# A table of turns for TensorE, another order within a chunk, and a last chunk made ready in halves

## What was changed

A table (TURNS) gives, for each chunk from 3 to 15, which add_parts, which sums and which tower step stand ahead of its form stage; before, a formula gave them. Only the first six pairs of chunks (0 to 11) are summed in pairs, and chunks 12 to 15 each alone; before, it was seven pairs and two single ones. From chunk 7 on, VectorE and ScalarE save chunk c-1 ahead of preparing chunk c. Within a chunk the fields and squares form first, then far, then near, each behind its own wait; VectorE makes the far products before the near ones. The last chunk is made ready and formed in two halves of four groups of gathered rows. The order of fields and squares in bank 3 alternates sides, and side_of addresses the saved copies to match. Last, the dense part of the last tower step stands ahead of the last add_parts.

```diff
--- before.py
+++ after.py
@@ -44,7 +44,8 @@
 SLOTS = 2
 
 X2 = 2 * X
-NP = NC // 2
+NP = (T - 1) * CT // 2
+NA = NP + CT
 KEPT = CT
 
 HPB = BANK // J
@@ -134,7 +135,12 @@
 
         near_bank = [psum[:, n, :].rearrange("p (g q h) -> p h g q", q=TWO, h=F) for n in range(2)]
         far_bank = psum[:, 2, :].rearrange("p (x h) -> p h x", h=HALF)
-        wide_bank = psum[:, 3, :].rearrange("p (x r f) -> p r f x", r=F // F4, f=F4)
+        wide_bank = psum[:, 3, :].rearrange("p (n q r f) -> p r f n q", q=Q, r=F // F4, f=F4)
+
+        def side_of(sums, side):
+
+            return sums.rearrange("p f (n s q) -> p s f n q", s=QPC, q=Q)[:, side]
+
         ps_parts = psum[:, 4, 0:2 * J].rearrange("p (k j) -> p k j", k=2)
         ps_x = psum[:, 5, 0:2 * P].rearrange("p (k x) -> p k x", k=2)
         ps_h1 = psum[:, 6, :].rearrange("p (m x) -> p m x", m=M1)
@@ -183,7 +189,9 @@
         rows_turned = sem("rows_turned")
         stems_ready = sem("stems_ready")
         blocks_ready = sem("blocks_ready")
+        far_products_ready = sem("far_products_ready")
         products_ready = sem("products_ready")
+        gathered_last = sem("gathered_last")
         w0_turned = sem("w0_turned")
         w0_t_saved = sem("w0_t_saved")
         w0_packed = sem("w0_packed")
@@ -232,6 +240,32 @@
         FAR_AT, SQUARE_AT, NEAR_AT = NN, NN + NF, NN + NF + SQUARED // HPB
         STARTS = [start_row[:, :, f] for f in range(F)]
 
+
+
+        TURNS = {
+            3: (None, [(0, 0)], None),
+            4: (None, [(0, 1)], None),
+            5: (0, [(1, 0)], None),
+            6: (None, [(1, 1)], None),
+            7: (1, [(2, 0)], (0, 0)),
+            8: (None, [(2, 1)], (0, 1)),
+            9: (2, [(3, 0), (3, 1)], (0, 2)),
+            10: (3, [(4, 0)], (1, 0)),
+            11: (None, [(4, 1)], (1, 1)),
+            12: (4, [(5, 0), (5, 1)], (1, 2)),
+            13: (5, [(6, 0), (6, 1)], (2, 0)),
+            14: (6, [(7, 0), (7, 1)], (2, 1)),
+            15: (7, [(8, 0), (8, 1)], (2, 2)),
+        }
+
+        LATE = 7
+
+        def parts_of(c):
+
+            if c < NC - 1:
+                return [(c, 0, GC)]
+            return [(c, 0, QUAD), (c + 1, QUAD, GC)]
+
         def v_bank(n):
             return 4 + n % 3
 
@@ -282,7 +316,8 @@
                     g = c * GC + j
                     pool.indirect_dma_start(rows[:, c % CT, j * D:(j + 1) * D], None, table,
                                             bass.IndirectOffsetOnAxis(idx[:, g:g + 1], 0)
-                                            ).then_inc(gathered[c % CT], 16)
+                                            ).then_inc(gathered_last if c == NC - 1 and j >= QUAD
+                                                       else gathered[c % CT], 16)
 
         @block.vector
         def _(dve):
@@ -399,35 +434,47 @@
                 v = v_near[:, k * HPB:(k + 1) * HPB, :].rearrange("p h j -> p (h j)")
                 nc.vector.tensor_tensor(v, v, psum[:, v_bank(NEAR_AT + k), :], ALU.add).then_inc(v_added, 1)
 
-            def turn_rows(c):
-
-                dve.wait_ge(gathered[c % CT], (c // CT + 1) * GC * 16)
-                if c >= SLOTS:
+            def turn_rows(c, first, end):
+
+                if end < GC:
+                    dve.wait_ge(gathered[c % CT], (c // CT * GC + end) * 16)
+                elif first:
+                    dve.wait_ge(gathered_last, (end - first) * 16)
+                else:
+                    dve.wait_ge(gathered[c % CT], (c // CT + 1) * GC * 16)
+                if c >= SLOTS and not first:
                     dve.wait_ge(products_ready, c - SLOTS + 1)
                     dve.wait_ge(blocks_ready, c - SLOTS + 1)
                     dve.wait_ge(near_formed, c - SLOTS + 1)
-                nc.vector.transpose(stems[:, c % SLOTS, :, 0:F], rows[:, c % CT, :]).then_inc(stems_ready, 1)
-                nc.vector.transpose(turned[c % SLOTS], rows[:, c % CT, :]).then_inc(rows_turned, 1)
-
-            def form_products(c):
-
-                dve.wait_ge(rows_turned, c + 1)
-                dve.wait_ge(stems_ready, c + 1)
-                own = pairs[:, c % SLOTS, :, :]
-                by_quarter = turned[c % SLOTS].rearrange("p (g u f) -> p g u f", g=GC, u=4)
-                fields = stems[:, c % SLOTS, :, 0:F].rearrange("p g (u f) -> p g u f", u=4)
-                for s in range(1, F4):
-                    n, start = F4 - s, near_row(s, 0, 0)
-                    nc.vector.tensor_tensor(own[:, :, start:start + 4 * n].rearrange("p g (u i) -> p g u i", u=4),
-                                            by_quarter[:, :, :, 0:n], fields[:, :, :, s:F4], ALU.mult)
-                shape = [P, GC, F4, F4]
+                own = rows[:, c % CT, first * D:end * D]
+                nc.vector.transpose(stems[:, c % SLOTS, first:end, 0:F], own).then_inc(stems_ready, 1)
+                nc.vector.transpose(turned[c % SLOTS][:, first * F:end * F], own).then_inc(rows_turned, 1)
+
+            def form_products(c, n, first, end):
+
+                dve.wait_ge(rows_turned, n + 1)
+                dve.wait_ge(stems_ready, n + 1)
+                own = pairs[:, c % SLOTS, first:end, :]
+                by_quarter = turned[c % SLOTS][:, first * F:end * F].rearrange("p (g u f) -> p g u f", u=4, f=F4)
+                fields = stems[:, c % SLOTS, first:end, 0:F].rearrange("p g (u f) -> p g u f", u=4)
+                shape = [P, end - first, F4, F4]
                 for half in range(2):
                     start = NEAR + half * SQ
                     last = nc.vector.tensor_tensor(
                         own[:, :, start:start + SQ].rearrange("p g (i j) -> p g i j", i=F4),
                         by_quarter[:, :, 2 * half, :].unsqueeze(3).to_broadcast(shape),
                         fields[:, :, 2 * half + 1, :].unsqueeze(2).to_broadcast(shape), ALU.mult)
+                last.then_inc(far_products_ready, 1)
+                for s in range(1, F4):
+                    m, start = F4 - s, near_row(s, 0, 0)
+                    last = nc.vector.tensor_tensor(own[:, :, start:start + 4 * m].rearrange("p g (u i) -> p g u i", u=4),
+                                                   by_quarter[:, :, :, 0:m], fields[:, :, :, s:F4], ALU.mult)
                 last.then_inc(products_ready, 1)
+
+            def prepare(c):
+                for n, first, end in parts_of(c):
+                    turn_rows(c, first, end)
+                    form_products(c, n, first, end)
 
             def save_far(c):
 
@@ -439,20 +486,18 @@
                 for side in range(QPC):
                     for k in range(F // F4):
                         last = nc.vector.tensor_copy(
-                            chunk_of(field_t, c)[k * F:(k + 1) * F, :, side * X // 2:(side + 1) * X // 2],
-                            wide_bank[side * SIDE:side * SIDE + F, k, :, :])
+                            side_of(chunk_of(field_t, c), side)[k * F:(k + 1) * F],
+                            wide_bank[side * SIDE:side * SIDE + F, k])
                 last.then_inc(fields_saved, 1)
 
-            turn_rows(0)
-            form_products(0)
+            prepare(0)
             dve.wait_ge(near_cleared, 1)
             dve.wait_ge(left_saved, F // 4)
             form_moved_far(0)
             for quarter in range(2):
                 form_moved_near(quarter)
             form_moved_near_squares().then_inc(moved_near_ready, 1)
-            turn_rows(1)
-            form_products(1)
+            prepare(1)
             dve.wait_ge(left_saved, F // 2 * 3 // 4)
             form_moved_near(2)
             dve.wait_ge(left_saved, F // 2)
@@ -462,41 +507,41 @@
             form_moved_near(3).then_inc(moved_near_ready, 1)
             add_own_squares()
             save_far(0)
-            turn_rows(2)
-            form_products(2)
+            prepare(2)
             save_far(1)
             for k in range(NN):
                 add_moved(k)
-            for c in range(3, NC - 1):
-                turn_rows(c)
-                form_products(c)
-                save_far(c - 1)
-            save_far(NC - 2)
-            turn_rows(NC - 1)
-            form_products(NC - 1)
+            for c in range(3, NC):
+                if c >= LATE:
+                    save_far(c - 1)
+                prepare(c)
+                if c < LATE:
+                    save_far(c - 1)
             save_far(NC - 1)
 
         @block.scalar
         def _(act):
             def form_blocks(c):
 
-                act.wait_ge(stems_ready, c + 1)
-                if c >= SLOTS:
-                    act.wait_ge(near_formed, c - SLOTS + 1)
                 slot = c % SLOTS
-                fields = stems[:, slot, :, 0:F]
-                nc.scalar.activation(stems[:, slot, :, F:WIDE], fields[:, :, HALF:F], ACT.Square)
-                yield
-                nc.scalar.activation(pairs[:, slot, :, NEAR_PAIRS:NEAR], fields[:, :, 0:HALF], ACT.Square)
-                if c == 0:
```

(169 more changed lines are left out.)

## The computation

```python
e = jnp.stack([tbl_f[ids[:, f]] for f in range(32)], axis=1)      # 512 x 32 x 32
x = e
for W in (W0, W1):                       # 1024 x 128 and 4096 x 128
    z = jnp.einsum('bhd,bmd->bhmd', e, x).reshape(b, n * prev, k)
    x = jnp.einsum('bpd,pj->bjd', z, W)
    res.append(x)
z = jnp.sum(jnp.concatenate(res, axis=1), axis=-1)                # 512 x 256
h = jnp.concatenate([z, dense_ctx], axis=1)
h = jnp.maximum(h @ W_top1 + b_top1, 0.0)                         # 512 wide
h = jnp.maximum(h @ W_top2 + b_top2, 0.0)                         # 256 wide
y = h @ W_top3
```

## Baseline

| | |
|---|---|
| time, median of 3 runs | 206.2 us (204.69 to 206.22) |
| profiled execution, time and span | 206.33 us, 204.5 us |
| TensorE matmul busy (PE) | 182.6 us, 89% |
| VectorE busy (DVE) | 133.3 us, 65% |
| ScalarE busy (ACT) | 116.0 us, 57% |
| GpSimd busy (POOL) | 127.1 us, 62% |
| mean granted TensorE clock, share of full speed | 0.967 |
| chain that ended last: GpSimd's gathers | 57% |
| chain that ended last: TensorE | 16% |

### One profiled run, no edit

One profiled execution on the slowest core, in us unless ns is written; L12 is line 12 of the kernel. 1 busy time (PEld: TensorE's weight loads), 2 busy tenths in 40 slices (PEclk: granted clock), 3 DMA queues, 4 the chain that ended last, 5 costly groups with the idle time before them and its releaser, 6 DMA issues.

```text
span 204.5 us, 7723 instructions
## 1 busy us (share of the span) xinstructions
PE 182.6 (89%) x3306; PEld 155.5 (76%) x3306; DVE 133.3 (65%) x445; ACT 116.0 (57%) x320; POOL 127.1 (62%) x150
## 2 busy tenths in 40 slices
PE   2899999963899999997999994899999849999995
PEld 2455554553779999997999893799998849989984
DVE  6710999999999999929393819584747397300500
ACT  2245878791918787929384809375656276015612
POOL 3777878787777777777777777777777771000000
PEclk9999999998799999999699999699999979999999
DMA  5998100000111100010011110100111010000000
GB/s 132 289 249 213 16 13 16 13 3 18 16 16 18 16 16 16 16 16 16 13 18 18 18 17 13 16 16 16 16 18 13 16 17 10 0 3 3 3 3 0
DMA packets 12486, 6.93 MB, mean 34 GB/s; under 512 B 3346, under 2 KB 12178, under 8 KB 12452
## 3 DMA queue, kind: packets, MB, share of 16 engines
q1 hardware_dynamic: 8356, 4.33, 8.8%
q0 software_dynamic: 4096, 2.11, 6.9%
HBM read 6.43 MB, written 0.00 MB: 31 GB/s over the span
## 4 chain that ended last, share of the span: by engine, by line
POOL 57%; issue 19%; PE 16%; DVE 4%; DMA 2%; ACT 1%; POOLq 1%
POOL rows L283 57%; PE psum L622 16%; DMA rows<-in_rows,idx 2%; DVE left_space L441 1%; DVE pairs L421 1%; POOLq L57 1%; DVE pairs L426 1%; DVE blocks L293 1%; ACT left_space L534 0%; DVE left_space L437 0%; DVE dense_t L294 0%; DVE start_row L291 0%; DVE stems L409 0%; ACT left_space L524 0%; ACT left_space L614 0%
## 5 line engine op out<-in xcount | busy, mean ns | idle before, releaser
L283 POOL DMA_INDIRECT rows<-in_rows,idx x128 | 125.9, 984 | 41.4 <-issue 38.7
L622 PE MATMUL psum<-blocks,pairs 64*64 64x64 f32 (+1 forms) x1536 | 39.7, 232 | 8.1 <-DVE w_space L437 5.3
L622 PEld LDWEIGHTS psum<-blocks,pairs 64*64 64x64 f32 (+1 forms) x1536 | 35.7, 145 | 14.0 <-issue 13.6
L409 DVE STREAM_TRANSPOSE stems<-rows 128x256 f32<-128x256 f32 x16 | 7.1, 444 | 39.3 <-DMA rows<-in_rows,idx 39.2
L497 ACT COPY blocks<-stems 32x256 f32<-32x256 f32 x64 | 25.5, 399 | 0.6
L622 PE MATMUL psum<-w_rest,w_sb 128*128 128x400 f32 x64 | 24.0, 539 | 1.0 <-DVE w_rest L310 1.0
L488 ACT ACTIVATE stems<-stems 128x128 f32<-128x128 f32 x16 | 5.0, 310 | 34.6 <-DVE stems L409 29.6
L421 DVE TENSOR_TENSOR pairs<-psum,stems 128x224 f32<-128x224 f32 (+6 forms) x112 | 23.9, 284 | 0.5
L622 PEld LDWEIGHTS psum<-w_rest,w_sb 128*128 128x128 f32 x64 | 13.1, 207 | 11.7 <-issue 3.0
L622 PE MATMUL psum<-blocks,stems 128*64 128x128 f32 x256 | 19.3, 300 | 2.5 <-DVE w_sb L441 2.1
L622 PE MATMUL psum<-left_space,top 128*128 128x128 f32 (+1 forms) x144 | 19.4, 288 | 1.7 <-ACT left_space L528 1.2
(11 more groups left out here) (81 smaller groups left out, 231.1 us busy)
## 6 DMA issues: line engine op xcount, KB each, us to landing
w_sb<-in_L_rec_W SPq DMA_DIRECT2D x4, 512.0 KB, 6.8
rows<-in_rows,idx POOLq DMA_INDIRECT x128, 2.4
top<-in_W_top SPq DMA_DIRECT2D x2, 512.0 KB
w_space<-in_L_rec_W SPq DMA_DIRECT2D x2, 256.0 KB, 3.2
w_sb<-in_L_rec_W SPq DMA_DIRECT2D x4, 128.0 KB, 5.7
ids_sb<-in_ids SPq DMA_DIRECT2D x1, 64.0 KB, 2.0
dense<-in_dense_ctx SPq DMA_DIRECT2D x1, 32.0 KB, 3.2
top_ctx<-in_W_top SPq DMA_DIRECT2D x1, 32.0 KB
```

What stands on the lines that cost most here:

```text
L283: pool.indirect_dma_start(rows[:, c % CT, j * D:(j + 1) * D], None, table, bass.IndirectOffsetOnAxis(idx[:, g:g + 1], 0)).then_inc(gathere ...
L409: nc.vector.transpose(stems[:, c % SLOTS, :, 0:F], rows[:, c % CT, :]).then_inc(stems_ready, 1)
L622: return nc.tensor.matmul(*args, **kw)
```

## Expected

TensorE was taken to set the time where the change acts. From 206.2 us, 12.2 us of stops and slow work came off and 1.5 us of new waits were added: 195.5 us, range 191.5 to 200.5 us.

## On the chip

The kernel now needs 3.9% less time.

The kernel with the change takes 197.4 us (median of 10 runs, 196.14 to 198.65), against 206.1 us for the kernel before beside it. The ratio is 0.961, with a 95% interval from 0.956 to 0.966. The profiled execution has a span of 196.7 us, against 204.5 us.

A forecast was written before the change was run, and what follows sets the result against it.

The forecast's parts named there:

- TensorE as the bound, and the stops as the gain: TensorE sets the time where the change acts; running without stops from chunk 7 gives 12.2 us less.
- Slow work behind a stop: TensorE's work behind each idle stop ran slowly, at the lower granted clock: some 4.5 us more over three stretches.
- New waits for fields copies: Far forms behind the fields, so copies end later against the last sums: 1.2 us wait there, 0.3 us at other turns.
- Halving the last chunk gives little: At the last chunk's form stage, halving gives little of itself, because a full TensorE arrives after its rows have landed.
- The strongest way to the other side: Early saves delay products, about 1.5 us wait in each of nine late turns: 209 us; slower by over 1% given 0.03.
- the count of costs: New TensorE waits for copies: 1.2 us against the last sums and 0.3 us at other turns, 1.5 us in all.

## Afterwards

### Why the prediction was right in its direction and 2 us too low

The main cause of the gain is that TensorE no longer runs out of work, or waits long for copies, between chunks 7 and 15. The stretch from the first near sums to the last ones took 125.7 us before and 114.1 us after, 11.6 us less, while the last gather was issued at 168.3 and 168.6 us. The last near sums were reached sooner because sums and tower steps that had stood behind the last arrival of rows were done before it: 23.9 us of the span followed chunk 14's form stage, where 33.5 us had. Two parts of the change do this together, the table that brings the work forward and the copies (saves) put ahead of each chunk's preparation; either one alone leaves stops. With the old table of turns put back, TensorE waited 7.2 us for four chunks' blocks and the kernel took 204.9 us, 0.988 of the kernel before beside it. With the saves put behind the products again, it waited 2.8 us for one far copy, lost another 2.9 us to slow matmuls behind it, and the kernel took 202.8 us, 0.977 of the kernel before. The whole change took 197.4 us, 0.961 of it.

Point by point:

- TensorE as the bound, and the stops as the gain: right. The prediction counted 7.7 us of idle time and 4.5 us of slow work behind it as removable, and 1.5 us of new waits. The measured sum of that stretch, 11.6 us, is 0.9 us better than the 10.7 us that are left of these; smaller stops of 0.3 us or so, which it had left out, went too. The rest of the 0.9 us is not itemised.
- Slow work behind a stop: right. With the saves put behind the products again, far sums that take 1.97 us at the full granted clock took 3.68 us after 2.79 us of waiting, at a granted clock of 0.50. The Trainium skill, page "TensorE: Matmul & The Clock Gate", Part 1, says that the array's clock is gated to half (1.2 for 2.4 GHz) when the engine has been idle, and comes back with activity; the trace agrees, with 3.68 against 1.97 us for the same 32 matmuls at the two levels. But not every stop costs this: with the old table of turns put back, 16 matmuls took 1.09 us behind a wait of 2.15 us and 1.97 us behind one of 3.07 us.
- New waits for fields copies, estimated at 1.2 and 0.3 us: right in size, 0.95 us in the last turn and 0.45 us in turn 13. The prediction put them down to far forming behind the fields, which is part of it: with the old order within a chunk, they were 0.50 us and nothing. The halves have a share in the first as well: with the last chunk whole it was 0.47 us.
- Halving the last chunk gives little: right. With the last chunk made ready whole the kernel took 196.9 us (0.952 of the kernel before, interval 0.943 to 0.961), against 197.4 us (0.961); in the traces the halves cost about 0.8 us.
- The strongest way to the other side, saves that make TensorE wait for products in nine late turns: it did not happen. No wait for products stands in the late turns. Even with the old order within a chunk, which waits for all products before the first matmul, there was none, and the kernel took 193.9 us (0.938 of the kernel before).
- The step that failed is where the count of costs began. The sum looked at the stages from chunk 7 on, and took the new order within a chunk as a matter of the late turns only. But it holds for the early chunks too, where TensorE waits on VectorE's copies. Before, chunk 1's far stage went in at 48.06 us, between VectorE's far copy and its fields copies. After, fields come first, so the whole form stage stood behind copies that ended at 50.46 us, and ran at the low clock; that made chunk 2's form stage 1.3 us later. Chunk 3's form stage then waited 0.79 us for the fields copies of chunk 2, which ended at 69.20 us, where before it had started with far at once; that is another 0.9 us. The near sums of chunks 0 and 1 began at 72.35 instead of 70.11 us, 2.2 us that nothing later took up. With far first again in chunks 0 to 6 they began at 70.17 us, and the kernel took 194.9 us (0.942 of the kernel before).
- One more term was not in the sum: the last tower's 32 matmuls took 5.47 us in the profiled execution, against 3.84 us before, 1.6 us more, in a last stretch at a granted clock of 0.81 (1.00 before). The kernel's executions fall into two groups, 196.1 to 196.7 us and 198.0 to 198.7 us, about as far apart as this. That the groups are those with the fast and the slow tower is a guess, since only one of them was traced. What decides the tower's speed isn't settled: kernels with the same two waits (0.94 and 0.46 us) ahead of the tower showed 3.84 us as well.
- The dense part moved ahead of the last add_parts was not in the sum either, and the rows show that it only moved a wait: before, TensorE waited 0.51 us ahead of add_parts and not at all ahead of the tower; after, it waited 0.46 us ahead of the tower and not ahead of add_parts.

So the sum came within 2 us partly because its errors went both ways: the stretch it looked at was 0.9 us better than predicted, the part it left out 2.2 us worse, and the last tower up to 1.6 us worse.

So of the change's parts, the table and the saves first carry the gain, halving gives nothing, and the new order within a chunk costs. With the old order and all else kept the kernel was at 193.9 us, 0.938 of the kernel before (interval 0.930 to 0.946) against 0.961 (0.956 to 0.966). In two traces that both have the slow tower the old order ends 3.5 us earlier: 2.3 us of that are gained by the first near sums, and 0.9 us are waits for fields copies. The alternating sides in bank 3 were not tried by themselves.

### What to carry to other kernels

When an engine stands idle at even intervals for data that arrive at a fixed pace, and has a backlog after the last arrival, move the backlog into the gaps, and at the same time put the copies that this backlog reads ahead of the other engines' own waits for arrivals; either half alone leaves stops, and the long ones (2.8 and 3.1 us here) are paid again as slow matmuls. When an order is changed inside a helper that every chunk calls, read the trace at the first calls too, since their neighbours differ. Where an engine has no long stops later on, 2 us lost early are 2 us lost at the end, as here.

### What the runs showed of the hardware

The same 32 matmuls of the last tower took 3.84 us in four traces of changed kernels, at a granted clock of 1.00, and 5.47 us in three, at 0.81 or 0.82 over the last stretch, each time behind the same 0.46 us wait. So a sequence with short waits near its end can fall on either side of the clock's drop, and a single trace of it can mislead by 1.6 us.

Matmul busy time hid part of the gain. TensorE's busy time only went from 182.6 to 180.4 us, though the span fell by 7.8 us and the work was all but the same (3438 matmuls against 3306, since chunks 12 and 13 are summed each alone); of 100 us from 80 us on, the busy time rose by 8% (91.9 to 99.5 us) and the number of matmuls by 21% (1960 to 2372). The mix of stages differs too, but the slow matmuls of before count as busy.
